# Turns two batches ahead in three banks, and four buffers for the rows that the experts send out

## The chip, the cores and the metric

One core of a Trainium2 chip runs the whole program. The metric is device time in microseconds (us), the median of three runs: 1316.61 us before the change (1315.64 to 1323.21).

## The reference

The input is x, 16 batches of 512 tokens with 128 features (float32), and a 512 by 512 adjacency matrix. Four layers follow one another, each added to its own input:

1. a graph convolution on the normalised x, with two batch norms;
2. a layer of eight experts, two for each token: `h = relu(x @ W1[e].T + b1[e])`, `y = h @ W2[e].T + b2[e]`, summed with softmax weights (hidden width 512);
3. a graph network with two aggregations and four LSTMs over windows of 1 to 4 tokens;
4. a layer of eight experts in which all tokens of a batch share one choice. The choice comes from the mean over the batch of its tokens, through a softmax, a cap on the load, a second softmax and a top 2. The layer ends in a layer norm.

The change touches layer 2 (its *expert stage*) and the start of layer 4 (its *routing stage*).

## The kernel before, in words

The program is a chain of stages, each with its own semaphores and a barrier at its end: `prepare`, `first_graph`, `second_graph`, `gate_stage`, `experts`, `third_graph`, `lstms`, `routing`, `last_block`. Nothing of a stage starts before the one ahead of it has ended. Within a stage each engine has its own list of work, written out in order, and waits on semaphores. Float32 products are made of three products of high and low halves, so many tiles exist twice (`xH` and `xL`).

**Expert stage** (`experts`, lines 845 to 1107). `gate_stage` has sorted the 2 x 8192 pairs of token and expert by expert, and each expert's rows are filled up to whole tiles of 512 rows. 16384 rows fill 32 tiles; 39 are always worked through, which is the worst case. A slot that holds no token gets token 0 (line 792 takes the greater of the decoded number and 0), so the empty slots of a tile all name the same row. For each tile j:

- GpSimd (POOL) gathers four times 128 token rows into `xt`, four buffers (L929), and loads the tile's expert weights, 1 MB, into `w`, three buffers (L920). Both go on the software queue.
- TensorE (PE) turns the rows (L1054); ScalarE (ACT) and VectorE (DVE) make halves (L949, L1001). PE multiplies with the first weights (`first`), ACT adds the bias and applies relu (`hidden`, L959 and L963), DVE makes the low half (`low`, L1013), PE multiplies with the second weights (`second`) into bank 4 or 5.
- DVE adds the second bias (`y_sum`, L1021), PE turns the sum back into rows in bank 7 (`turn_y`, L1084), ACT copies them into a buffer of `yt` (`y_rows`, L969), and SyncE (SP) stores the buffer in HBM, 256 KB (`keep`, L889).

ACT's order in round j is: the halves of tile j + 1, `hidden` for the last two parts of tile j, `y_rows(j - 1)`, then `hidden` for the first two parts of tile j + 1. From the third tile on `y_rows` waits until the store that used the same buffer has landed, two tiles earlier:

```
                if j >= 2:
                    act.wait_ge(yout[j % 2], 16 * (j // 2))
```

SP's order in round j is: sometimes a load or a store of the last layer's weights (`last_parts`, every fourth round), the bias of tile j + 3 (L884, 2.5 KB, once tile j's sums are done), then the store of tile j - 1. All of SP's transfers go on the hardware queue. `hidden` for the first part of a tile waits for that tile's bias.

**Routing stage** (`routing`, lines 1559 to 1806). For each batch t, PE turns the LSTM output from columns to rows: `turn(t)`, eight matmuls into bank 6 or 7 (L1773, L1774). DVE adds it to x (L1665) and makes the moments (L1669, L1673); ACT takes the root (`deviations`, L1630), DVE the reciprocal and `nmr`, minus mean times reciprocal (L1678, L1680); ACT normalises into `xt` (`scale`, four instructions, L1639). GpSimd adds the layer norm's shift to x once ACT has read it (L1617). PE turns the normalised rows back into columns (`turn_back`, four transposes, L1782, banks 1 to 3); ACT and DVE make halves (`x_high`, L1645; `x_low`, L1685) and ACT the sums over tokens. The helper `unrolled(n, parts)` writes the order of an engine: in step s it calls each part in turn for batch s minus the part's lag. The orders are

- PE: `turn(s)`, `turn_back(s - 1)`
- DVE: `norm(s)` (the sum and the moments), `x_low(s - 3)`, `scales(s)` (reciprocal and `nmr`)
- ACT: `deviations(s)`, `x_high(s - 2)`, `scale(s)`

After the sixteenth batch a chain of some fifty small instructions makes the choice of experts, the chosen weights are loaded, and the stage ends.

Of the kernel before, what the change touches and what calls it, by code (L numbers as in the profile page):

```python
# [14 lines left out]
P = 128  # L15
B, S, D = 16, 512, 128
T = B
N = S
# [501 lines left out]
def unrolled(n, parts):  # L520


    for s in range(n + max(lag for _, lag in parts)):
        for fn, lag in parts:
            if 0 <= s - lag < n:
                fn(s - lag)
# [318 lines left out]
def experts(nc, ps, res, d, xs, ys, split, hsplit):  # L845

    R = 4
    WR = 3
    XR = 4
    with Stage() as ctx:  # L850
        def sb(n, s, dt=F32):
            return ctx.enter_context(nc.sbuf_tensor(f"e_{n}", s, dt))

        def sem(n):
            return ctx.semaphore(nc, f"e_{n}")
# [5 lines left out]
        hf = sb("hf", [P, 2, N])  # L861
        hH, hL = sb("hH", [P, R, N], F32R), sb("hL", [P, R, N], F32R)
        yf = sb("yf", [P, 2, N])
        yt = sb("yt", [P, 2, K, P])
        raw = sb("raw", [P, 2, 2 * GH])
        parts = sb("parts", [P, 2, 2, 2 * GH], F32R)
        rin = [sem(f"last_in{r}") for r in range(2)]
# [2 lines left out]
        win = [sem(f"weights{r}") for r in range(WR)]  # L870
        bin_ = [sem(f"biases{r}") for r in range(WR)]
        xin = [sem(f"x_in{r}") for r in range(XR)]
        yout = [sem(f"y_out{r}") for r in range(2)]
        xtd, xh, xl = sem("x_turned"), sem("x_high"), sem("x_low")
        m1, m2 = sem("hidden_sums"), sem("hidden_used")
        hfd, hha, hhd, lod = sem("hidden"), sem("high_act"), sem("high_dve"), sem("low")
# [3 lines left out]
        @block.sync  # L880
        def _(sp):
            def load(j):
                e = sp.value_load(res.tile_expert[0:1, j:j + 1], min_val=0, max_val=E - 1)
                sp.dma_start(bias[:, j % WR, :], d["fb"][bass.ds(e, 1), :, :].rearrange("o p n -> (o p) n"))\  # L884
                    .then_inc(bin_[j % WR], 16)

            def keep(j):
                sp.wait_ge(yev, j + 1)
                sp.dma_start(ys[j * N:(j + 1) * N, :].rearrange("(k p) n -> p k n", p=P), yt[:, j % 2])\  # L889
                    .then_inc(yout[j % 2], 16)  # L890

            for j in range(WR):
                load(j)
            for j in range(NT):
                if j % 4 == 0 and 0 <= j // 4 - 2 < E:
                    r = j // 4 - 2
                    sp.wait_ge(rlo, r + 1)
                    sp.dma_start(hsplit[r], parts[:, r % 2].rearrange("p y n -> p (y n)").bitcast(F32))\
                        .then_inc(rout[r % 2], 16)
                if j % 4 == 0 and 0 <= j // 4 - 1 < E:  # L900
                    r = j // 4 - 1
                    sp.dma_start(raw[:, r % 2, :], d["hw"][r]).then_inc(rin[r % 2], 16)
                if j + WR < NT:
                    sp.wait_ge(m2, (j + 1) * FJ)
                    sp.wait_ge(yfd, j + 1)
                    load(j + WR)
                if j:
                    keep(j - 1)
            keep(NT - 1)
            for r in range(2):  # L910
                sp.wait_ge(yout[r], 16 * len(range(r, NT, 2)))
                sp.wait_ge(rout[r], 16 * (E // 2))

        @block.gpsimd
# [28 lines left out]
        @block.scalar  # L943
        def _(act):
            def x_high(j):
                act.wait_ge(xtd, j + 1)
                if j >= 2:
                    act.wait_ge(m1, (j - 1) * FJ)
                act.activation(xH[:, j % 2, :], ps[6][:, :], ACT.Copy).then_inc(xh, 1)  # L949

            def hidden(c):
                j = c // FJ
                b = bias[:, j % WR, c % FJ:c % FJ + 1]
                if c % FJ == 0:
                    act.wait_ge(bin_[j % WR], 16 * (j // WR + 1))
                act.wait_ge(m1, c + 1)
                if c >= 2:
                    act.wait_ge(lod, c - 1)
                act.activation(hf[:, c % 2, :], ps[c % R][:, :], ACT.Relu, bias=b).then_inc(hfd, 1)  # L959
                if not high_by_dve(c):  # L960
                    if c >= R:
                        act.wait_ge(m2, c - R + 1)
                    act.activation(hH[:, c % R, :], ps[c % R][:, :], ACT.Relu, bias=b).then_inc(hha, 1)  # L963

            def y_rows(j):
                act.wait_ge(ytd, j + 1)
                if j >= 2:
                    act.wait_ge(yout[j % 2], 16 * (j // 2))
                act.activation(yt[:, j % 2].rearrange("p k n -> p (k n)"), ps[7][:, :], ACT.Copy).then_inc(yev, 1)  # L969

            def last_high(r):
                act.wait_ge(rin[r % 2], 16 * (r // 2 + 1))
                if r >= 2:
                    act.wait_ge(rout[r % 2], 16 * (r // 2))
                act.activation(parts[:, r % 2, 0, :], raw[:, r % 2, :], ACT.Copy).then_inc(rhi, 1)

            x_high(0)
            hidden(0)
            hidden(1)
            for j in range(NT):  # L980
                c = j * FJ
                if j + 1 < NT:
                    x_high(j + 1)
                hidden(c + 2)
                hidden(c + 3)
                if j:
                    y_rows(j - 1)
                if j % 4 == 2 and 0 <= j // 4 - 1 < E:
                    last_high(j // 4 - 1)
                if j + 1 < NT:  # L990
                    hidden(c + 4)
                    hidden(c + 5)
            y_rows(NT - 1)
# [565 lines left out]
def routing(nc, ps, res, d, rt, hsplit):  # L1559

    with Stage() as ctx:
# [3 lines left out]
        def sem(n):  # L1565
            return ctx.semaphore(nc, f"h_{n}")
# [94 lines left out]
        def _(dve):  # L1661
            def norm(t):
                dve.wait_ge(turned, t + 1)
                x = res.XT[:, groups(t), :]
                dve.tensor_tensor(x, ps[6 + t % 2][:].rearrange("p (k n) -> p k n", n=P), x, ALU.add)\  # L1665
                    .then_inc(added, 1)
                dve.wait_ge(added, t + 1)
                for c in range(t * K, (t + 1) * K):
                    ins = dve.bn_stats(stats[:, c, :], res.XT[:, c, :])  # L1669
                ins.then_inc(statd, 1)  # L1670
                dve.wait_ge(statd, t + 1)
                for c in range(t * K, (t + 1) * K):
                    ins = dve.bn_aggr(mean[:, c, :], stats[:, c, :])  # L1673
                ins.then_inc(mvd, 1)
# [90 lines left out]
        @block.tensor  # L1765
        def _(pe):
            def turn(t):
                if t >= 2:
                    pe.wait_ge(added, t - 1)
                for k in range(K):  # L1770
                    c = cols(t * K + k, P)
                    o = ps[6 + t % 2][:, k * P:(k + 1) * P]
                    pe.matmul(o, res.HL[:, c], res.identR[:, :], start=True, stop=False)  # L1773
                    ins = pe.matmul(o, res.HH[:, c], res.identR[:, :], start=False, stop=True)  # L1774
                ins.then_inc(turned, 1)

            def turn_back(t):
                pe.wait_ge(normed, t + 1)
                if t >= 3:
                    pe.wait_ge(xl, t - 2)  # L1780
                for k in range(K):
                    ins = pe.transpose(ps[1 + t % 3][:, k * P:(k + 1) * P], xt[:, t % R, k, :], res.ident[:, :])  # L1782
                ins.then_inc(back, 1)

            unrolled(B, [(turn, 0), (turn_back, 1)])
            pe.wait_ge(win, 64)
            pe.wait_ge(xh, B)
            pe.matmul(ps[0][0:B, 0:E], xsum[:, :], wr[:, :], start=True, stop=True).then_inc(mm, 1)
            pe.wait_ge(rk, E + 1)
            pe.wait_ge(step, 6)  # L1790
            pe.matmul(ps[1][0:B, 0:E], ones[:, 0:B], a["rw"][:, :], start=True, stop=True).then_inc(mm, 1)
            pe.wait_ge(step, 39)
            for x, c in enumerate(("i1", "i2")):
                pe.matmul(ps[2][0:1, x * B:(x + 1) * B], col[c][:, 0:1], res.ident[0:B, 0:B],
                          start=True, stop=True)
            pe.matmul(ps[3][:, 0:2 * B], ones[:, :], pd[:].rearrange("p x b -> p (x b)"), start=True, stop=True)
            for x, n in enumerate(("o1", "o2", "dense")):
                ins = pe.transpose(ps[4][0:E, x * B:(x + 1) * B], a[n][:, :], res.ident[0:B, 0:B])
            ins.then_inc(mm, 1)
            pe.wait_ge(step, 42)  # L1800
            for x in range(2):
                for f in range(GJ):
                    o = (x * GJ + f) * B
                    pe.matmul(ps[6][:, o:o + B], hb1[:, f * P:(f + 1) * P], denseT[:, x, :],
                              start=True, stop=True)
            pe.matmul(ps[5][:, 0:B], b2[:, :], denseT[:, 2, :], start=True, stop=True).then_inc(mm, 1)
# [380 lines left out]
```

## Time and profile before

| what | before |
|---|---|
| median of three runs | 1316.61 us |
| the profiled execution | 1313.6 us, span 1312.0 us |
| busy shares of the span | PE 77%, DVE 71%, ACT 64%, POOL 35% |
| L1013, DVE, expert stage, 156 times | 108.0 us busy, 693 ns each |
| L929, POOL, expert stage, 156 gathers | 162.1 us busy, 1039 ns each |
| stores of expert rows, 39 times 256 KB | median 5.0 us from issue to landing |

The profile is of one execution. An engine's busy time leaves out waiting. PE's weight loads (PEld) are listed apart from its matmuls. In a timeline row the first number is the start in us from the start of the span, the second the time taken, and what stands in brackets at the end is how long the engine had been idle and what ended that idle time. The granted clock is TensorE's, as a part of 2.4 GHz.

### The profile page before, as it was taken

The numbers are of one execution on the slowest core, as the hardware profiler recorded it, in microseconds if no ns is written. First come the engines' busy times: TensorE is split into PE (matmuls) and PEld (weight loads), VectorE is DVE, ScalarE is ACT, GpSimd is POOL, SyncE is SP. The second block draws the span as 40 slices with busy tenths as digits, with TensorE's granted clock in tenths as the row PEclk, the third lists the DMA queues.
The fourth block names the chain that finished last, engine by engine and source line by source line (L and its number), as shares of the span: only waits on it lengthen the run. The fifth ranks groups of instructions, "written<-read, shape, count | busy, mean of one in ns | idle before, by whom it ended". The sixth has DMA issues, their size and how long they took to land. (4 is left out here: it accounts for less than half of the span.)

```text
span 1312.0 us, 17630 instructions
## 1 busy us (share of the span) xinstructions
PE 1010.7 (77%) x4731; PEld 822.7 (63%) x4731; DVE 935.9 (71%) x2532; ACT 835.5 (64%) x1578; POOL 463.1 (35%) x583
## 2 busy tenths in 40 slices
PE   1785658644999999871578898899888995749996
PEld 1564437523888888651467676677887875638775
DVE  7687869894667666542577774977789777738886
ACT  3675857495888888742244444977778764646663
POOL 2000730004777777705777740121122212312221
PEclk9898975555999999976699789999999995569998
DMA  5597002102899898964233210000000000035551
GB/s 203 196 317 255 0 25 65 41 1 90 256 270 262 272 289 279 210 131 117 82 83 112 53 31 0 1 1 1 0 1 0 1 0 3 1 98 153 165 174 55
DMA packets 67800, 140.93 MB, mean 107 GB/s; under 512 B 14256, under 2 KB 43456, under 8 KB 59904
## 3 DMA queue, kind: packets, MB, share of 16 engines
q0 software_dynamic: 21616, 82.86, 22.9%
q1 hardware_dynamic: 46096, 57.04, 13.0%
q8 instruction: 37, 0.61, 0.2%
q14 instruction: 51, 0.42, 0.1%
HBM read 100.29 MB, written 39.58 MB: 107 GB/s over the span
## 5 line engine op out<-in xcount | busy, mean ns | idle before, releaser
L929 POOL DMA_INDIRECT e_xt<-token_rows,slot_token x156 | 162.1, 1039 | 177.3 <-POOLq L90 130.1
L1495 ACT ACTIVATE g_gates<-bank,lb 128x512 f32<-128x512 f32 (+1 forms) x252 | 141.4, 645 | 61.2 <-PE bank L281 57.4
L1013 DVE TENSOR_TENSOR e_hL<-e_hf,e_hH 128x512 fp32r<-128x512 f32 x156 | 108.0, 693 | 99.7 <-ACT e_hH L963 98.3
L1170 POOL DMA_INDIRECT f_y<-slot_rows,pos x128 | 123.5, 965 | 39.0 <-issue 39.0
L1471 POOL CAST g_xsL<-HL 128x512 fp32r<-128x512 f32 (+1 forms) x56 | 48.7, 871 | 243.1 <-PE bank L281 176.3
L959 ACT ACTIVATE e_hf<-bank,e_bias 128x512 f32<-128x512 f32 x156 | 107.9, 692 | 18.9 <-PE bank L281 9.1
L279 PE MATMUL bank<-g_xsH,lwL 128*128 128x512 f32 (+1 forms) x204 | 75.3, 369 | 20.0 <-ACT g_xsH L1504 17.5
L963 ACT ACTIVATE e_hH<-bank,e_bias 128x512 fp32r<-128x512 f32 x117 | 80.3, 687 | 0.0
L281 PE MATMUL bank<-g_xsH,lwH 128*128 128x512 f32 (+1 forms) x204 | 73.8, 362 | 0.0
L280 PE MATMUL bank<-g_xsL,lwH 128*128 128x512 f32 (+1 forms) x204 | 73.8, 362 | 0.0
L279 PE MATMUL bank<-e_hH,e_w 128*128 128x512 f32 x156 | 63.2, 405 | 12.5 <-DVE e_hL L1013 12.2
L1889 ACT ACTIVATE i_hf<-bank,bias 128x512 f32<-128x512 f32 x64 | 44.6, 696 | 42.4 <-PE bank L281 39.6
L279 PE MATMUL bank<-e_xH,e_w 128*128 128x512 f32 x156 | 69.1, 443 | 2.7 <-DMA e_w<-split_parts 2.7
L1280 DVE SCALAR_TENSOR_TENSOR XT<-f_y,p,XT 128x128 f32<-128x128 f32 x128 | 36.6, 347 | 43.2 <-DMA f_y<-slot_rows,pos 42.7
L498 POOL TENSOR_TENSOR c_hL<-c_h,c_hH 128x512 fp32r<-128x512 f32 x16 | 28.6, 1785 | 108.5 <-DVE c_hH L481 108.5
L280 PE MATMUL bank<-e_xL,e_w 128*128 128x512 f32 x156 | 62.5, 400 | 0.0
L281 PE MATMUL bank<-e_xH,e_w 128*128 128x512 f32 x156 | 62.3, 399 | 0.0
L281 PE MATMUL bank<-e_hH,e_w 128*128 128x512 f32 x156 | 62.0, 398 | 0.0
L280 PE MATMUL bank<-e_hL,e_w 128*128 128x512 f32 x156 | 61.7, 395 | 0.0
L1928 DVE TENSOR_TENSOR i_hL<-i_hf,i_hH 128x512 fp32r<-128x512 f32 x64 | 43.9, 687 | 21.4 <-ACT i_hH L1893 11.9
L279 PE MATMUL bank<-f_aH,f_xL 128*128 128x512 f32 x64 | 31.2, 487 | 35.7 <-DVE f_xL L1233 35.7
L279 PEld LDWEIGHTS bank<-g_xsH,lwL 128*128 128x128 f32 x204 | 38.8, 190 | 31.0 <-issue 26.9
(370 smaller groups left out, 3329.6 us busy)
## 6 DMA issues: line engine op xcount, KB each, us to landing
e_w<-split_parts POOLq DMA_DIRECT2D x39, 1024.0 KB, 5.7
split_parts<-b_parts SPq DMA_DIRECT2D x16, 1024.0 KB, 4.8
last_w<-last_parts POOLq DMA_DIRECT2D x32, 512.0 KB, 4.6
slot_rows<-e_yt SPq DMA_DIRECT2D x39, 256.0 KB, 5.0
b_raw<-in_tosplit SPq DMA_DIRECT2D x16, 512.0 KB, 5.8
XT<-in_x_tm SPq DMA_DIRECT2D x4, 1024.0 KB, 11.9
token_rows<-d_xt SPq DMA_DIRECT2D x16, 256.0 KB, 2.3
last_parts<-e_parts SPq DMA_DIRECT2D x8, 512.0 KB, 5.4
```

Of the source, the lines that this page charges most:

```text
L279: pe.matmul(out, lo, rhi, start=start, stop=False)
L280: pe.matmul(out, hi, rlo, start=False, stop=False)
L281: return pe.matmul(out, hi, rhi, start=False, stop=stop)
L929: pool.indirect_dma_start(out=xt[:, j % XR, k, :], out_offset=None, in_=xs, in_offset=bass.IndirectOffsetOnAxis(ap=res.slot_token[:, c:c + ...
L959: act.activation(hf[:, c % 2, :], ps[c % R][:, :], ACT.Relu, bias=b).then_inc(hfd, 1)
L963: act.activation(hH[:, c % R, :], ps[c % R][:, :], ACT.Relu, bias=b).then_inc(hha, 1)
L1013: dve.tensor_tensor(hL[:, c % R, :], hf[:, c % 2, :], hH[:, c % R, :].bitcast(F32), ALU.subtract).then_inc(lod, 1)
L1170: pool.indirect_dma_start(out=y12[:, t % YR, x, k, :], out_offset=None, in_=ys, in_offset=bass.IndirectOffsetOnAxis(ap=res.pos[:, x, c:c + ...
L1471: pool.tensor_copy(w.shaped(xsL[:, v % XR, 0:w.n]), w.tokens(res.HL, g, c, s).bitcast(F32))\
L1495: ins = act.activation(gates[:, k % GR, gate, 0:w.n], ps[4 * u + gate][:, 0:w.n], ACT.Tanh if gate == 2 else ACT.Sigmoid, bias=res.lb[:, o ...
L1889: act.activation(hf[:, c % 2, :], ps[q][:, :], ACT.Gelu, bias=b).then_inc(hfd, 1)
L1928: dve.tensor_tensor(hL[:, q, :], hf[:, c % 2, :], hH[:, q, :].bitcast(F32), ALU.subtract).then_inc(lod, 1)
```

## The change

In the routing stage `turn` gets three banks, 5 to 7, in place of two, it waits for the sum of three batches earlier in place of two, and PE's order puts `turn_back` two batches behind `turn` in place of one. In the expert stage `yt` gets four buffers with a semaphore each, in place of two; `y_rows` waits for the store of four tiles earlier. No instruction with work is added or taken away.

```diff
 def experts(...)
+    YR = 4
...
-        yt = sb("yt", [P, 2, K, P])
+        yt = sb("yt", [P, YR, K, P])
...
-        yout = [sem(f"y_out{r}") for r in range(2)]
+        yout = [sem(f"y_out{r}") for r in range(YR)]
...
-                sp.dma_start(ys[j * N:(j + 1) * N, :].rearrange("(k p) n -> p k n", p=P), yt[:, j % 2])\
-                    .then_inc(yout[j % 2], 16)
+                sp.dma_start(ys[j * N:(j + 1) * N, :].rearrange("(k p) n -> p k n", p=P), yt[:, j % YR])\
+                    .then_inc(yout[j % YR], 16)
...
-                if j >= 2:
-                    act.wait_ge(yout[j % 2], 16 * (j // 2))
-                act.activation(yt[:, j % 2].rearrange("p k n -> p (k n)"), ps[7][:, :], ACT.Copy).then_inc(yev, 1)
+                if j >= YR:
+                    act.wait_ge(yout[j % YR], 16 * (j // YR))
+                act.activation(yt[:, j % YR].rearrange("p k n -> p (k n)"), ps[7][:, :], ACT.Copy).then_inc(yev, 1)
 def routing(...)
-                dve.tensor_tensor(x, ps[6 + t % 2][:].rearrange("p (k n) -> p k n", n=P), x, ALU.add)\
+                dve.tensor_tensor(x, ps[5 + t % 3][:].rearrange("p (k n) -> p k n", n=P), x, ALU.add)\
...
-                if t >= 2:
-                    pe.wait_ge(added, t - 1)
+                if t >= 3:
+                    pe.wait_ge(added, t - 2)
...
-                    o = ps[6 + t % 2][:, k * P:(k + 1) * P]
+                    o = ps[5 + t % 3][:, k * P:(k + 1) * P]
...
-            unrolled(B, [(turn, 0), (turn_back, 1)])
+            unrolled(B, [(turn, 0), (turn_back, 2)])
```

## Rows read from the trace of the kernel before

**Rows 1.** Windows of 20 us, routing and expert stage: busy us by engine, clock, DMA.
```profile
1100.00:1120.00 20.00, 14.73 (x68) 13.79 (x67) 14.73 (x67) 13.95 (x40) 6.63 (x6) 0.50 0.00 1
...
560.00:580.00 20.00, 10.24 (x35) 7.92 (x34) 5.24 (x9) 5.79 (x10) 0.57 (x1) 0.67 0.75 141
```

**Rows 2.** Timeline of DVE in the routing stage.
```profile
1094.02 0.68 DVE L1665 TENSOR_TENSOR XT<-bank,XT 128x512 f32<-128x512 f32 x1
...
1096.60 0.64 DVE L1680 SCALAR_TENSOR_TENSOR h_nmr<-h_mean,h_inv 128x4 f32<-128x4 f32 x1
...
1105.86 0.69 DVE L1665 TENSOR_TENSOR XT<-bank,XT 128x512 f32<-128x512 f32 x1 [1.27 <-PE bank L1774]
...
1107.49 0.38 DVE L1673 BATCH_NORM_AGGREGATE h_mean<-h_stats 128x2 f32<-128x6 f32 x4
1107.79 0.66 DVE L1685 TENSOR_TENSOR HL<-bank,HH 128x512 fp32r<-128x512 f32 x1
1108.36 0.17 DVE L1678 RECIPROCAL h_inv<-h_dev 128x4 f32<-128x4 f32 x1
1108.57 0.16 DVE L1680 SCALAR_TENSOR_TENSOR h_nmr<-h_mean,h_inv 128x4 f32<-128x4 f32 x1
1109.08 0.69 DVE L1665 TENSOR_TENSOR XT<-bank,XT 128x512 f32<-128x512 f32 x1 [0.36 <-PE bank L1774]
...
1113.22 0.69 DVE L1665 TENSOR_TENSOR XT<-bank,XT 128x512 f32<-128x512 f32 x1 [1.27 <-PE bank L1774]
...
1145.85 0.69 DVE L1665 TENSOR_TENSOR XT<-bank,XT 128x512 f32<-128x512 f32 x1 [0.33 <-PE bank L1774]
```

**Rows 3.** Timeline of the other engines in the routing stage.
```profile
1095.94 1.28 POOL L1617 TENSOR_TENSOR XT<-XT,h_beta 128x512 f32<-128x512 f32 x1 [6.15 <-ACT h_xt L1639]
...
1108.76 1.65 ACT L1639 ACTIVATE h_xt<-XT,h_nmr,h_inv 128x128 f32<-128x128 f32 x4
...
1110.46 0.72 PEld L1782 LDWEIGHTS bank<-ident,h_xt 128*128 128x128 f32 x4 [1.61 <-ACT h_xt L1639]
...
1110.49 1.28 POOL L1617 TENSOR_TENSOR XT<-XT,h_beta 128x512 f32<-128x512 f32 x1 [2.87 <-ACT h_xt L1639]
...
1111.16 0.34 PEld L1773 LDWEIGHTS bank<-identR,HL 128*128 128x128 f32 x1
```

**Rows 4.** Waits of ACT in the expert stage: us in total, times, longest.
```profile
ACT e_yt L969 <- DMA slot_rows<-e_yt: 22.5, 5, 12.9
```

**Rows 5.** Timeline of ACT at the end of the expert stage, its copies of rows.
```profile
534.54 0.60 ACT L969 ACTIVATE e_yt<-bank 128x512 f32<-128x512 f32 x1 [0.43 <-PE bank L1084]
...
540.95 0.60 ACT L969 ACTIVATE e_yt<-bank 128x512 f32<-128x512 f32 x1 [0.43 <-PE bank L1084]
...
554.17 0.60 ACT L969 ACTIVATE e_yt<-bank 128x512 f32<-128x512 f32 x1 [5.86 <-DMA slot_rows<-e_yt]
...
573.85 0.60 ACT L969 ACTIVATE e_yt<-bank 128x512 f32<-128x512 f32 x1 [12.88 <-DMA slot_rows<-e_yt]
...
596.65 0.60 ACT L969 ACTIVATE e_yt<-bank 128x512 f32<-128x512 f32 x1 [2.71 <-PE bank L1084]
```

**Rows 6.** Timeline of SP's queue in the same stretch.
```profile
546.99 0.34 SPq L884 DMA_DIRECT2D e_bias<-in_fb  x1
547.38 2.43 SPq L889 DMA_DIRECT2D slot_rows<-e_yt  x1
...
560.47 0.34 SPq L884 DMA_DIRECT2D e_bias<-in_fb  x1
```

**Rows 7.** DMA issues from 546.9 to 549: size, us from issue to landing.
```profile
slot_rows<-e_yt SPq DMA_DIRECT2D x1, 256.0 KB, 26.4
```

**Rows 8.** Timeline of PE in the same stretch.
```profile
553.49 0.65 PE L1054 MATMUL bank<-ident,e_xt 128*128 128x128 f32 x4 [2.02 <-DMA e_xt<-token_rows,slot_token]
...
576.48 0.79 PE L279 MATMUL bank<-e_hH,e_w 128*128 128x512 f32 x1 [9.76 <-DVE e_hL L1013]
```

**Rows 9.** Window in the same stretch, columns as in the first group.
```profile
567.00:569.00 2.00, 0.00 (x0) 0.00 (x0) 0.00 (x0) 0.00 (x0) 0.00 (x0) 1.00 0.96 40
```

More of the change, by code:

```diff
@@ L909, in _ @@
             keep(NT - 1)
+            for r in range(YR):
+                sp.wait_ge(yout[r], 16 * len(range(r, NT, YR)))
             for r in range(2):
-                sp.wait_ge(yout[r], 16 * len(range(r, NT, 2)))
                 sp.wait_ge(rout[r], 16 * (E // 2))
```

## The prediction

> **What bounds the kernel now.** The two edits lie in two stages with a barrier behind each, so I read each stage by itself: first windows for who is busy, then the timeline of the engine that starts each round, then what ended its idle time.
>
> In the routing stage no engine is full: in 20 us DVE works 14.7, PE 14.7, ACT 14.0, POOL 6.6, at a granted clock of 0.50, the lower level of 1.2 GHz [rows 1]. So latency sets the pace. DVE's sum with x (L1665) opens each batch, and it waits for PE, 1.27 and 0.36 us by turns [rows 2]. Follow one loop: the sum at 1105.86, `nmr` done at 1108.73 [rows 2]; ACT scales from 1108.76 to 1110.41; PE turns back at 1110.46 and only then, its order being fixed, starts the next turn at 1111.16 [rows 3]; the sum that needs it starts at 1113.22 [rows 2]. That is 2.87 + 0.03 + 1.65 + 0.05 + 0.70 + 2.06 = 7.36 us, and it spans two batches: 3.68 us for each. Fourteen batches from 1094.02 to 1145.85 [rows 2] give 3.70.
>
> In the expert stage the pace is 6.41 us for a tile (540.95 less 534.54), until two copies of rows wait for a store: until 554.17 (5.86 us) and until 573.85 (12.88 us) [rows 5]. They are 18.7 of the 22.5 us of such waits; the other three come to 3.8 us [rows 4, 5]. In window 567 to 569 no engine works, while the DMA engines are busy 0.96 of the time and move 40 GB/s [rows 9]. The store that ended the longer wait was issued at 547.38 and took 26.4 us [rows 6, 7]. PE lost 9.76 us there, waiting for a low half that hung behind ACT's copy [rows 8]. The stretch has a cause in the program: 16384 rows fill 32 tiles, 39 are worked through, and empty slots all gather token 0. The last tiles' gathers are thus reads of one row, and the slow stretches come once for each of them. I take them to be there in every execution, with or without the change.
>
> **The change part by part.**
>
> *Turns two ahead, three banks.* PE now issues `turn(t + 3)` behind `turn_back(t)`, so the same loop spans three batches: 7.36 / 3 = 2.45 us for each. The bank wait is never last: it asks for a sum three batches old. `turn_back` comes later in PE's order by one turn, but its halves are wanted by ACT two batches later, with a whole batch to spare; it costs nothing. What is late next is DVE itself. From the sum to `nmr` it needs 2.71 us (1105.86 to 1108.57, with `x_low` in between), and the next sum starts within the 0.16 us of `nmr` [rows 2]: 2.8 us for a batch. ACT's 14.0 and PE's 14.7 of 20 us, at 3.68 us for a batch, are 2.6 and 2.7 us [rows 1]: just under.
>
> One thing lengthens DVE's round. `nmr` took 0.64 us in the second batch and 0.16 us in the fifth; the long one started at 1096.60 and ended at 1097.24, and GpSimd's add ran from 1095.94 to 1097.22 [rows 2, 3]. It was held until the add ended. In the slower rounds of today the two don't meet again: `nmr` ends at 1108.73, the add follows from 1110.49 to 1111.77, and the next `nmr` comes later [rows 2, 3]. At 2.8 us for a batch they meet each time: the add ends 3.04 us after an `nmr`, and the next would start 2.63 us after it. So I take 3.05 us for a batch, and 2.8 as the other end. The Trainium skill, SBUF — State Buffer, section Who interferes with whom, has a rule that speaks against this change: a DVE instruction with two SBUF inputs and a GpSimd instruction that reads SBUF block each other for the whole instruction. By it a batch costs 3.05 us, without it 2.8; the held `nmr` agrees with it.
>
> The third sum could start when the second `nmr` ends, 1097.2; the sixteenth then at 1097.2 + 13 x 3.05 = 1136.9 in place of 1145.85: 9.0 us earlier (12.2 at 2.8 us for a batch). Everything behind it moves along, since the choice of experts needs the last batch's sums. Bounds: 6 us (3.3 us for a batch, halfway back to today) and 12.2.
>
> *Four buffers for the rows.* A copy now waits for the store of four tiles earlier. The wait until 573.85 was for the store of two tiles earlier; that store is now wanted two rounds later, 12.8 us at the pace of today, by which time it has landed. So this wait goes. What is late next? Two things. First, SP issues the bias of a tile on the same queue, just ahead of each store (546.99, then the store at 547.38, the next bias at 560.47 [rows 6]). With the change SP gets to that next bias some 8 us sooner, but it still stands behind the 26.4 us store. ACT needs it for `hidden` of tile 37, which is one tile further than where ACT stands today at 573.85 (`hidden` of tile 36 follows that copy). Second, the gather of tile 38 is the last slow one and ends with the slow stretch, some time after 569 [rows 9]; PE can't turn that tile before. No row shows when that bias lands. From below it lands at once, as transfers do outside the slow stretch, and only the gathers hold; from above it lands with the store ahead of it, at 573.8. I take the upper one, being in one queue with that row. Then at 573.85 ACT goes on one tile further than today: 596.65 - 573.85 = 22.8 us of work are left today, 22.8 - 6.4 = 16.4 with the change, and the stage ends 6.4 us earlier. The wait until 554.17 buys nothing of its own: PE waited for its gather until 553.49 anyway [rows 8].
>
> The Trainium skill, DMA: Bandwidth & Descriptors, section Queues, rings and completion order, says that a DMA engine takes turns between its queues and takes one queue's work in order. By it the bias is late with the store; no row here shows the bias itself.
>
> Bounds for this edit: nothing, if bias loads and gathers together hold ACT as long as the store did; 17.2 us if neither holds anything (540.95 + 6 x 6.41 = 579.4 in place of 596.65). The three small waits come to 3.8 us, lie in a stage where PE is full, and I put 0.5 us on them.
>
> *Sum.* 9.0 + 6.4 + 0.5 = 15.9 us, some 16. The profiled execution has a span of 1312.0 us and a time of 1313.6, 3.0 us under the median of 1316.6; I take the same 16 off the median: **1300.5 us**. The forecast's own range is 1297 to 1305. About 1% (13 us) is what a measurement of this kernel can tell from no change.
>
> **The rivals.**
>
> *Only routing pays.* The tail of the expert stage is bound by the slow gathers and the bias loads so firmly that the last copy comes where it does today. For it: the window with no engine at work and DMA busy [rows 9]. Against it: the weights and gathers of the last tile were issued while ACT stood still, so some of their time was hidden behind its wait. Gain 9 us, 1307.5 us.
>
> *Both pay in full.* `nmr` is held for less, 2.8 us for a batch (12.2), and biases land at once, so that the gathers alone bind: PE's restart at 576.48 [rows 8] is one round ahead of its turn of tile 38, so 596.65 - 576.48 - 6.4 = 13.8 us are left from that turn, and it could come about 572.8, with the end of the slow stretch; 586.6, 10 us sooner. Against it: the held `nmr` and the shared queue. Gain 22 us, to 29 at the bounds: 1294.5, at best 1287.
>
> *The stores collide (slower).* Today ACT's wait also keeps SP back: two stores of 256 KB and the last half-megabyte of split weights leave only after the slow stretch. With four buffers they enter it. If they share its 40 GB/s [rows 9] with the gather of tile 38, half a megabyte and one store delay it by 0.79 MB / 40 GB/s = 20 us; the stage then ends 20 - 6 = 14 us later than today, and with routing's 9 the kernel is 5 us slower, 1321.5 us. It decides against the change from a delay of 15.4 us on. Against it: the store queue was never empty in the slow stretch today either, so the gathers were already sharing.
>
> *Routing stays as it is.* If something other than PE's order set the pace, the edit there would be void and only the experts' 7 us remain: 1309.5 us. Against it: each sum's idle time was ended by PE [rows 2].
>
> **How the numbers follow.** Forecast 0.55; only routing 0.18; both in full 0.18; collision 0.04; routing void 0.05. The forecast lies mostly beyond 1%: 0.50 of its 0.55, with both in full 0.68. Within 1%: 0.05 + 0.18 + 0.05, and half of the collision, together 0.29; slower 0.03. The range goes from the middle of both in full to beyond only routing: 1291 to 1309.
>
> **What would show it.** Routing: sums 3.05 us apart, idle time ahead of them ended by nothing of PE, each `nmr` near 0.4 us and ending with GpSimd's add; at 2.8 us apart the hold was wrong, at 3.7 the loop was. Experts: no wait of a copy for a store at the end; in its place `hidden` of tiles 36 or 37 idle although its sums are done, until about 573, and the last copy near 590. If PE waits there for gathers or weights instead, the bias was not last. A last copy at 596 would make the tail's term wrong.

## The result, and the profile after

The changed kernel takes 1304.07 us in the median of four runs (1303.05 to 1306.81); the kernel before, run beside it, 1319.91 us (1315.64 to 1325.69). The ratio is 0.9879 with a 95% interval of 0.9849 to 0.9908: 1.2% faster, 16 us by the ratio. The forecast was 16 us less than before, at 1300.5 us, in a range of 1291 to 1309.

The two profiled executions are 10.6 us apart (spans of 1312.0 and 1301.4 us). Cut at the stages' first instructions after the barriers, the difference is this:

| from | to | before, us | after, us |
|---|---|---|---|
| start | start of the third layer (first table load) | 600.55 | 596.73 |
| there | start of the routing stage (first load by SP) | 488.79 | 491.66 |
| there | start of the last block (load of gamma) | 81.92 | 73.15 |
| there | end | 140.74 | 139.86 |

The routing stage gives 8.8 us and the end of the expert stage 3.8. The third layer, which the change doesn't touch, took 2.9 us longer in this pair; over the ten profiles of this study that stretch lies between 488.6 and 494.9 us, with and without either edit, so this part is chance.

**Routing.** The timeline after, DVE and GpSimd only, in the middle of the stage:

```profile
1104.13 1.27 POOL L1619 TENSOR_TENSOR XT<-XT,h_beta 128x512 f32<-128x512 f32 x1 [1.78 <-ACT h_xt L1641]
...
1104.99 0.44 DVE L1682 SCALAR_TENSOR_TENSOR h_nmr<-h_mean,h_inv 128x4 f32<-128x4 f32 x1
...
1105.35 0.68 DVE L1667 TENSOR_TENSOR XT<-bank,XT 128x512 f32<-128x512 f32 x1
...
1107.19 1.27 POOL L1619 TENSOR_TENSOR XT<-XT,h_beta 128x512 f32<-128x512 f32 x1 [1.78 <-ACT h_xt L1641]
...
1108.04 0.44 DVE L1682 SCALAR_TENSOR_TENSOR h_nmr<-h_mean,h_inv 128x4 f32<-128x4 f32 x1
1108.40 0.68 DVE L1667 TENSOR_TENSOR XT<-bank,XT 128x512 f32<-128x512 f32 x1
```

The sums (L1667) are 3.05 us apart, and the brackets that named PE in [rows 2] are gone: DVE idles ahead of no sum but the first. From the fourth batch on each `nmr` (L1682) takes some 0.44 us (the first took 0.16, ahead of any add, the next two 0.62 and 0.56). The one at 1104.99 ends at 1105.43, GpSimd's add, which began at 1104.13, at 1105.40. What happened once in [rows 2, 3] now happens in every batch but the first.

**Experts.** ACT's waits in the expert stage (us in total, times, longest), where [rows 4] named the stores:

```profile
ACT e_yt L971 <- PE bank L1086: 19.8, 39, 2.7
ACT e_hf L961 <- DMA e_bias<-in_fb: 13.2, 3, 6.9
```

and its timeline at the end of the stage, against [rows 5]:

```profile
541.36 0.60 ACT L971 ACTIVATE e_yt<-bank 128x512 f32<-128x512 f32 x1 [0.43 <-PE bank L1086]
...
553.00 0.69 ACT L961 ACTIVATE e_hf<-bank,e_bias 128x512 f32<-128x512 f32 x1 [2.62 <-DMA e_bias<-in_fb]
...
562.53 0.69 ACT L961 ACTIVATE e_hf<-bank,e_bias 128x512 f32<-128x512 f32 x1 [3.67 <-DMA e_bias<-in_fb]
...
577.12 0.69 ACT L961 ACTIVATE e_hf<-bank,e_bias 128x512 f32<-128x512 f32 x1 [6.95 <-DMA e_bias<-in_fb]
...
592.72 0.60 ACT L971 ACTIVATE e_yt<-bank 128x512 f32<-128x512 f32 x1 [2.71 <-PE bank L1086]
```

No copy waits for a store any more: all 39 waits of a copy are for PE. In their place the first `hidden` of tiles 35, 36 and 37 waits for that tile's 2.5 KB of bias. The last copy comes at 592.72 in place of 596.65. SP's queue in this stretch, against [rows 6]:

```profile
547.57 2.35 SPq L890 DMA_DIRECT2D slot_rows<-e_yt  x1
...
558.30 0.34 SPq L885 DMA_DIRECT2D e_bias<-in_fb  x1
```

This store took 29.3 us to land, until 576.9, and the bias of tile 37 is the transfer at 558.30; ACT, which wants that bias, went on at 577.12. PE in the same stretch:

```profile
553.53 0.66 PE L1056 MATMUL bank<-ident,e_xt 128*128 128x128 f32 x4 [1.53 <-DMA e_xt<-token_rows,slot_token]
...
564.11 0.66 PE L1056 MATMUL bank<-ident,e_xt 128*128 128x128 f32 x4 [2.87 <-DMA e_xt<-token_rows,slot_token]
...
574.29 0.66 PE L1056 MATMUL bank<-ident,e_xt 128*128 128x128 f32 x4 [1.99 <-DMA e_xt<-token_rows,slot_token]
...
579.26 0.79 PE L279 MATMUL bank<-e_hH,e_w 128*128 128x512 f32 x1 [3.58 <-DVE e_hL L1015]
```

The wait of 9.76 us of [rows 8] has shrunk to 3.58 us, and the gathers of tiles 36, 37 and 38 are now each waited for; in the kernel before, PE waited for the one of tile 36 [rows 8] but not for the last two.

### The profile page after: what moved, and what is told of

It is laid out like the page before. It is cut to its first block and busy times, and to the rows that moved or that the text cites. A ratio compares the mean times of both kernels' runs of the same rounds, so it can differ in the third digit from the quotient of the medians.

```text
span 1301.4 us, 17628 instructions
## 1 busy us (share of the span) xinstructions
PE 1013.4 (78%) x4731; PEld 821.5 (63%) x4731; DVE 939.5 (72%) x2532; ACT 837.5 (64%) x1578; POOL 463.3 (36%) x583
## 5 line engine op out<-in xcount | busy, mean ns | idle before, releaser
L498 POOL TENSOR_TENSOR c_hL<-c_h,c_hH 128x512 fp32r<-128x512 f32 x16 | 28.6, 1785 | 107.9 <-DVE c_hH L481 107.9
```

## The experiments

All are timed against the kernel before on the same chip. The theory: PE's order was the bound of the routing stage, and now it is `nmr` held by GpSimd; the store wait at the end of the expert stage came from gathers that read one row again and again, and four buffers move the wait to the bias behind the store. Rivals: the third bank, not the order, did it; only routing paid; the slow stretch has nothing to do with what is gathered; the gathers alone bind the end.

### The routing edit alone

```diff
-    YR = 4
+    YR = 2
```

> The changed kernel with two buffers for the expert rows again, so only the edit of the routing stage is left. My theory: the routing stage is 8.8 us shorter than before, as in the profile of the changed kernel (82 us before, 73 after), sums 3.05 us apart, and the kernel 9 us faster; the wait of ACT for the store comes back (12 to 13 us at its longest) and the stage of the experts ends where it did before. Rival, that the two edits depend on each other: the gain is well under 6 us or over 13.

Ratio 0.9934 (0.9908 to 0.9960): 8.7 us. The routing stage lasts 73.40 us (1102.99 to 1176.39). The store waits are back, here 29.4 us in seven times; ACT at the end of the stage:

```profile
576.32 0.60 ACT L971 ACTIVATE e_yt<-bank 128x512 f32<-128x512 f32 x1 [14.07 <-DMA slot_rows<-e_yt]
...
606.35 0.60 ACT L971 ACTIVATE e_yt<-bank 128x512 f32<-128x512 f32 x1 [2.72 <-PE bank L1086]
```

That the stage ends "where it did before" missed: 606.35 against 596.65. With two buffers the end moves from one execution to the next (below). The runs of this kernel spread from 1301.9 to 1318.7 us, and the profile is of the slowest of them.

### The four buffers alone

The routing stage is put back whole, with two banks and the wait for the sum two batches back; its order:

```diff
-            unrolled(B, [(turn, 0), (turn_back, 2)])
+            unrolled(B, [(turn, 0), (turn_back, 1)])
```

> The changed kernel with the routing stage as before, so only the four buffers are left. My theory: the last copy of rows comes 4 to 6 us earlier, ACT waits for biases (13 us in all) in place of stores, kernel 4 to 6 us faster. Rival (only routing pays): under 1.5 us, the 4 us between the two profiles being chance. Rival (the profile of before was a lucky one, and the four buffers are worth the difference between the medians): 7 us or more.

Ratio 0.9952 (0.9929 to 0.9975): 6.3 us, with an interval of 3.3 to 9.4. That is just over the theory's range of 4 to 6, just under the second rival's 7, which the interval leaves open, and far from "only routing pays". ACT waits for biases, 12.8 us in three times, and for no store; the last copy comes at 592.06. The routing stage lasts 81.90 us. The two edits alone add to 8.7 + 6.3 = 15.0 us, the change as a whole gave 16: within the noise they add up.

### The two halves of the routing edit

The order alone (banks 6 and 7 as before), and the third bank alone (order as before), both with two buffers for the rows:

```diff
...
-                if t >= 3:
-                    pe.wait_ge(added, t - 2)
+                if t >= 2:
+                    pe.wait_ge(added, t - 1)
...
-                    o = ps[5 + t % 3][:, k * P:(k + 1) * P]
+                    o = ps[6 + t % 2][:, k * P:(k + 1) * P]
```

> The edit of the routing stage with its third bank taken away (turns in banks 6 and 7, the wait for the sum two batches back), turn_back still two batches behind; two buffers for the expert rows. Theory: the order of PE did it, so the routing stage lasts 73 to 74 us as with the whole edit and sums are 3.05 us apart. Rival, that the third bank is needed for it: 76 us or more.

```diff
-            unrolled(B, [(turn, 0), (turn_back, 2)])
+            unrolled(B, [(turn, 0), (turn_back, 1)])
```

> The other half: three banks, but turn_back one batch behind turn as before; two buffers for the expert rows. Theory: nothing is gained, the routing stage lasts 82 us and sums are 3.7 us apart on the mean. Rival, that banks did it: 77 us or less.

One execution each (1310.12 and 1311.90 us), so the two say little of the whole kernel's time; but the stage's length hardly changes from one profile to the next: 72.9 to 73.4 us in five others with the new order, 81.9 us in both others with the old. With the order alone the stage lasts 73.44 us (1095.56 to 1169.00) and its sums are 3.03 us apart on the mean, as with the whole edit; with the bank alone 81.82 us (1087.66 to 1169.48) and 3.63, as before. The third bank by itself is worth nothing here, and the order needs no third bank.

### Other rows for the empty slots

Empty slots name differing token rows (slot's lane plus 128 times its column, modulo 52 columns) in place of row 0; what they compute is never read. First with the routing edit and two buffers, then with the whole change:

```diff
...
-            then(dve.tensor_scalar(res.slot_token[:], word[:], -float(134 * P), 0.0, ALU.add, ALU.max))
+            dve.wait_ge(spread_in, 1)
+            then(dve.tensor_scalar(found[:], word[:], -float(134 * P), None, ALU.add))
+            then(dve.scalar_tensor_tensor(hole[:], found[:], 0.0, away_token[:].rearrange("p a c -> p (a c)"),
+                                          ALU.is_lt, ALU.mult))
+            then(dve.tensor_tensor(res.slot_token[:], found[:], hole[:], ALU.max))
```

> The routing edit and two buffers, but empty slots gather token rows that all differ in place of all row 0 (two small VectorE instructions more in the gate stage, under 1 us). Theory: the slow stretch at the end of the expert stage comes from gathers that read one row. Then no window there has under 100 GB/s at a DMA share near 1, the wait of ACT for stores falls from 22.5 us to under 4, the last copy comes 14 to 18 us earlier than before, and the kernel is 23 to 27 us faster than before. Rival, that the stretch comes from the stores and loads at the end of the stage whatever they read: nothing changes against the run with the routing edit alone, 9 us.

Ratio 0.9776 (0.9744 to 0.9808): 29.5 us faster than before, more than the 23 to 27 expected, and some 21 us more than the routing edit alone. The runs lie within 1287.5 and 1290.7 us, where those with the routing edit alone spread over 17 us (12 runs against 6 here). Windows of its expert stage (busy us of PE, PEld, DVE, ACT, POOL; clock, DMA share, GB/s):

```profile
547.00:549.00 2.00, 2.00 (x10) 1.62 (x10) 1.70 (x3) 1.93 (x4) 1.49 (x2) 1.00 1.07 277
557.00:559.00 2.00, 2.00 (x10) 1.65 (x9) 1.20 (x3) 1.29 (x3) 1.58 (x2) 1.00 1.00 348
```

Where [rows 9] showed a DMA share of 0.96 and 40 GB/s with every engine idle, a share of 1.00 to 1.07 now moves 277 to 348 GB/s and PE never stops. Its granted clock is 1.00 here, against 0.67 on the mean of 560 to 580 before [rows 1], where PE stood still for 9.76 us [rows 8]; so some of the gain may be clock that PE no longer loses, and no run tells how much. The slowest store took 7.6 us to land, against 26.4 [rows 7]. ACT still waits for stores, 7.2 us in seven times of at most 1.5 us: more than the 4 us expected. The last copy comes at 579.01, 17.6 us earlier than before, as expected.

> The whole change, and empty slots gather differing rows. Theory: with quick gathers no store is late, so four buffers are worth nothing beside two: within 1.5 us of the run with two buffers and differing rows, some 23 to 27 us faster than before. Rival, that four buffers help apart from the slow gathers: 3 us or more faster than that run.

Ratio 0.9757 (0.9725 to 0.9789), the last copy at 576.35, no copy waits for a store. The median is 2.9 us below that of the kernel with two buffers, 1285.94 against 1288.86: near the rival's 3 us and beyond the theory's 1.5. The runs of the two kernels hardly overlap (1283.2 to 1287.8 and 1287.5 to 1290.7 us), so the theory that four buffers are worth nothing with quick gathers missed: the last copy came 2.66 us earlier, while ACT's waits for stores with two buffers were 7.2 us in all. How many us the buffers give is open, as the intervals of the two ratios overlap and the pair of profiles also differs by 3.5 us in the third layer.

### Biases loaded ahead

```diff
-        bias = sb("bias", [P, WR, FJ + 1])
+        bias = sb("bias", [P, NT, FJ + 1])
...
-            for j in range(WR):
+            for j in range(NT):
                 load(j)
...
-                    load(j + WR)
```

The semaphores of the biases change to match.

> The whole change, and the 39 tiles' biases are loaded at the start of the expert stage, ahead of every store (a buffer for each tile; SP's waits ahead of each store are kept). Theory: the bias behind a slow store is what ACT waits for at the end, 13 us in all. Then that wait is gone, PE's waits for the gathers of the last tiles stay (574 us for the last), the last copy comes at 587 to 590 in place of 592.7, and the kernel is 3 to 5 us faster than the changed one. Rival, that the gathers alone bind the end: the last copy stays within 1 us of 592.7.

Ratio 0.9836 (0.9813 to 0.9858), against 0.9879 for the change: some 5.7 us more, a little over the 3 to 5 expected; the two intervals overlap a little. ACT waits for no bias in the expert stage, the last copy comes at 586.92. PE's waits for the last gathers stay, though fewer:

```profile
564.16 0.66 PE L1055 MATMUL bank<-ident,e_xt 128*128 128x128 f32 x4 [2.36 <-DMA e_xt<-token_rows,slot_token]
...
573.66 0.66 PE L1055 MATMUL bank<-ident,e_xt 128*128 128x128 f32 x4 [1.28 <-DMA e_xt<-token_rows,slot_token]
```

The turn of tile 38 comes at 573.66, against 574.29 in the changed kernel. So the bias, not the gathers alone, held the end of the changed kernel, and without it the last copy comes 5.8 us earlier. That the gather is what holds the end now rests on these waits; with differing rows, where PE waits for no gather there, the last copy came another 10.6 us earlier (576.35).

### GpSimd's add later

On top of the whole change and the differing rows:

```diff
                 pool.wait_ge(normed, t + 1)
+                pool.wait_ge(nmd, min(t + 2, B))
```

> The whole change with differing rows for empty slots, and in the routing stage GpSimd's add of the shift waits for nmr of the batch after, so that the two no longer meet. Theory: nmr is held by that add. Then each nmr takes 0.16 us, sums are 2.8 us apart in place of 3.05, and the routing stage is 3 to 3.5 us shorter (70 us). Rival, that DVE is held by something else or that ACT's own round of 2.8 to 3.0 us is next: under 1.5 us.

```profile
1100.39 0.16 DVE L1692 SCALAR_TENSOR_TENSOR h_nmr<-h_mean,h_inv 128x4 f32<-128x4 f32 x1
1100.47 0.69 DVE L1677 TENSOR_TENSOR XT<-bank,XT 128x512 f32<-128x512 f32 x1
...
1100.70 1.27 POOL L1629 TENSOR_TENSOR XT<-XT,h_beta 128x512 f32<-128x512 f32 x1 [1.50 <-DVE h_nmr L1692]
...
1103.17 0.16 DVE L1692 SCALAR_TENSOR_TENSOR h_nmr<-h_mean,h_inv 128x4 f32<-128x4 f32 x1
1103.25 0.69 DVE L1677 TENSOR_TENSOR XT<-bank,XT 128x512 f32<-128x512 f32 x1
```

The add now starts behind an `nmr` and is over before the next. Every `nmr` takes 0.16 us, the sums are 2.78 us apart from the fourth on, and the routing stage lasts 68.98 us in place of 73.05: 4.1 us less, a little more than expected. The ratio to before is 0.9723 (0.9703 to 0.9744), a median of 1283.17 us: the fastest kernel of this study, 36 us under the 1319.26 of the kernel before beside it.

## Why the prediction held, and where it didn't

*The loop of the routing stage.* The prediction took the pace from one loop of 7.36 us that spans two batches, and said it would span three. The halves of the edit show that this was the order's doing and that the bank wait is never last. The 2.45 us a batch that this loop would allow is not to be seen in any run, since DVE's round is longer.

*DVE's round of 3.05 us.* Predicted 3.05 us for a batch, measured 3.05; the sixteen sums went 9.0 us faster from first to last (54.49 to 45.48 us), as forecast; the whole stage gained 8.8. The step rested on a single held `nmr` in [rows 2]. The run with the later add shows it: it took the hold away and 0.27 us a batch with it, as the other end of the bound (2.8) had it. The Trainium skill, SBUF — State Buffer, section Who interferes with whom, has a DVE instruction with two SBUF inputs contend with a GpSimd instruction that reads SBUF. The trace agrees: every `nmr` but the first, which no add met, ended 0.01 to 0.03 us after one.

*The tail of the expert stage.* The cause, gathers of one repeated row, was inferred from the program and the windows; the kernel with differing rows shows it. That the bias in SP's queue would be what ACT waits for next, and that it would land with the store ahead of it, was right, too. The price of 6.4 us agrees with the runs, 6.3 for the four buffers alone; by the pair of profiles it was 3.9. Two steps of it missed. First, SP got to the bias of tile 37 at 558.30, not 8 us before the 560.47 of [rows 6] but 2.2: it waits for `y_sum`, which stands in DVE's order behind low halves that themselves waited for the bias of tile 35. Second, the store ahead of that bias was taken to land at 573.8, as before; it took 29.3 us in place of 26.4 and landed at 576.9, and ACT went on at 577.12. In the kernel with the four buffers alone it was the same: 28.6 us, until 576.1, and ACT at 576.26. Why the store took longer stays open; SP now issues three stores between 547 and 570 in place of two. The Trainium skill, DMA: Bandwidth & Descriptors, section Queues, rings and completion order, has a queue's work taken in order on a DMA engine. A bias that is late by as much as the transfer ahead of it, and on time when it is loaded ahead of all, agrees with that.

That price and pair differ has to do with the two-buffer kernel. Its last copy came at 596.65, 606.35, 599.01 and 593.72 in four profiles (before, and three kernels with two buffers and slow gathers): 598.9 on the mean. With four buffers it came at 592.72 and 592.06. So the profile that the prediction read was a fairly short one, and the mean difference is 6.5 us. That 6.4 came out is thus partly luck: the end was forecast at 596.65 - 6.4 = 590.25 and came some 2 us later, and the end of the kernel before is on the mean some 2 us later than in the profile that was read. The prediction had the slow stretch in every execution; that what it costs with two buffers is not the same in each was not foreseen. In these four profiles ACT waited 22.5, 29.4, 25.1 and 17.8 us for stores, in the same order as the last copies. The runs of before spread over 15 us (23 runs) and those with four buffers over 5 (12 runs), which fits that.

*The three small waits.* 0.5 us were put on them. From the first copy of rows to the one at 540.95 and 541.36, the kernel before took 207.4 us and the changed one 208.7: nothing was gained there, and the term missed.

*The absolute time.* 1304.1 in place of 1300.5: the difference was right, the base was not. The median of before was 1316.6 in the runs shown and 1319.9 with those beside the changed kernel.

*The rivals.* "Only routing pays" falls with the four buffers alone, "routing stays as it is" with the routing edit alone, and "both pay in full" with the rows of the changed kernel: `nmr` held from the second batch on and the biases late. What that rival forecast does come once each hold is taken away: the last copy at 586.92 with the biases ahead, against its 586.6, and sums 2.78 us apart with the later add. "The stores collide" would have put the turn of tile 38 some 20 us after 572.8; it came at 574.29. The chances of this rival are split 0.01 and 0.03 in the sums, not in halves as the text says, which changes nothing here.

## What to carry to other kernels

In a pipeline whose engines are all partly idle, follow one loop through its waits and count how many rounds it spans; moving one call in an engine's order by a round can be worth more than another buffer. When a wait on a buffer is long, ask why the transfer is slow before adding buffers: here buffers gave 6 us, and the cause, indices of padding that all name one row, 21. Small loads that something waits for don't belong in the queue behind large stores.

## What the runs showed of the hardware

Gathers of one repeated row are far slower than gathers of differing rows; why, no run here shows. In the slow stretch the DMA engines were as busy as elsewhere (0.96) at 40 GB/s [rows 9], and with differing rows 277 GB/s went through at a share of 1.07; the cost reached the stores and small loads of another queue, of which one store took 26.4 us [rows 7] in place of at most 7.6. With two buffers it also made the run time scatter: 17 us between the fastest and the slowest run of the kernel with the routing edit alone, 3 us with differing rows. Four buffers alone, with the slow gathers still there, bring this down to 5 us.

GpSimd's add held only the VectorE instruction that reads two inputs from SBUF: `nmr` took 0.43 to 0.62 us in place of 0.16. In the same add `x_low` and the reciprocal, which read one from there, took 0.66 and 0.17 us, as without it (1104.21 and 1104.79 in the changed kernel, against 1107.79 and 1108.36 in [rows 2]).
